# Cosine attention: the copy of the folded matrix goes from VectorE to ScalarE, and the next queries' high and low parts are made one batch later

## The chip, the cores and the metric

The kernel runs on the 8 cores of one Trainium2 chip. Each core runs the same program on its own data; nothing is exchanged. The metric is the device time of the slowest core in microseconds, as the median of several runs.

## The reference, cut to what matters

The model is four layers, each a gated cross attention and a gated feed-forward part, over x of 64 batches x 128 tokens x 128 channels with a context of 64 x 77 x 128. The change touches the attention of layer 1 alone:

```python
Qn, Kn, Vn = layernorm(Q), layernorm(K), layernorm(V)      # K = V = context
q, k, v = split(Qn @ wq), split(Kn @ wk), split(Vn @ wv)   # 16 heads of 64
qn, kn = l2norm(q), l2norm(k)                              # per head
attn = einsum('bhqd,bhkd->bhqk', qn, kn)                   # no softmax
out = einsum('bhqk,bhkd->bhqd', attn, v)
x = Q + out @ wo + bo
h = gelu(layernorm(x) @ w1 + b1)
return x + h @ w2 + b2
```

Since there is no softmax, the order of the products is free: the kernel forms, per batch, the small matrices vᵀk of each head, folds wo into them to one matrix of 1024 x 128 (on the chip 128 partitions x 1024 columns), and multiplies the normed queries by it.

## The kernel before, in words

Every core does the layers 0 and 1 for all 64 batches, and later stages for its own 8. The attention of layer 1 (class CosineAttention) is one stage of that chain. It goes over 16 groups of 4 batches, b = 0 to 3. The engines have queues of their own, written out by hand in the functions pe, act, pool and dve; each queue runs strictly in its order and engines wait for each other by semaphores.

In iteration b of group g TensorE (PE) issues, in this order: the keys' projection of the next batch (L1595 to L1597, "project k"), attend of the batch before (L1643), key_value of this batch (L1609), the next batch's value projection, through_wo of this batch (L1624: the matrix lands in PSUM slot 0), the next batch's query projection, and turn_queries of this batch (L1633). The feed-forward part of the group before is threaded through: its transposes and three of its four first products (L1661) in b = 1, the fourth in b = 2, its last product (mlp step 5, L1668) at the end of b = 3. The transposes of the next group's context (L1562) and queries (L1570) come in b = 2.

ScalarE (ACT) squares the keys and queries out of PSUM (L1735, L1739), copies them to SBUF (L1744, L1749), copies vᵀk (L1767) and the turned queries (L1761), takes the roots for the norms (L1755), and does the scaling of context and queries after their transposes (L1723, L1728), the feed-forward's steps (L1774, L1778) and its Gelu (L1782, in b = 3, with a table load; the next root loads the other table back).

VectorE (DVE) sums the squares (L1932), makes the inverse norms (L1940, L1944), scales the values (L1952, "values"), copies the matrix out of slot 0 into the single buffer ms (L1960, "copy_matrix"), and does the layer norms and residuals. It also splits the next group's scaled context and queries into a high and a low part of TensorE's rounded type (L1923, L1925, "parts"); the query projection in b = 3 waits for the queries' parts. GpSimd (POOL) scales the queries by their inverse norms (L1863).

Three PSUM slots of two banks each are shared: slot 0 holds the keys' projection, then the matrix; slot 1 the query projection, then vᵀk; slot 2 the values' projection, then the turned queries. So the keys' projection two batches ahead waits for the matrix's copy (semaphore ms), through_wo waits for the keys' copy, and turn_queries waits for values (semaphore vs).

Of the kernel before, what the change touches and what calls it, by code (L numbers as in the profile page):

```python
# [20 lines left out]
ACT = mybir.ActivationFunctionType  # L21
# [8 lines left out]
T = 4  # L30
# [17 lines left out]
def wait(eng, sem, value):  # L48

    if value > 0:  # L50
        eng.wait_ge(sem, value)
# [39 lines left out]
class Core:  # L91
# [115 lines left out]
    def pause(k, dve):  # L207

        dve.memset(k.paused[:], 0.0)
# [103 lines left out]
class TurnedAttention:  # L313
# [56 lines left out]
    def pe(a, pe, w):  # L370
# [126 lines left out]
        output(last, T - 1)  # L497

    def act(a, act, w):
        k, s = a.k, a.s  # L500
        misc = k.bank(a.MISC)
# [986 lines left out]
class CosineAttention:  # L1488
# [227 lines left out]
    def act(f, act):  # L1716
        k, s = f.k, f.s
        LT = k.ln_first(f.stage)
        misc = k.bank(f.MISC)

        def context(g):
            act.wait_ge(s["cT"], g.n + 1)
            act.activation(f.cnT[g.u], misc[:, 0:T * S], ACT.Identity, bias=f.bias1[:],  # L1723
                           scale=f.gain1[:]).then_inc(s["cnT"], 1)

        def queries_input(g):
            act.wait_ge(k.s_xT, LT + g.n + 1)
            act.activation(f.QnT[g.u], misc, ACT.Identity, bias=f.bias1[:], scale=f.gain1[:]).then_inc(s["QnT"], 1)  # L1728

        def squares(g, b, what):  # L1730
            m = g.n * T + b
            if what == "k":
                act.wait_ge(s["k"], m + 1)
                wait(act, s["ssk"], m)
                act.activation(f.sq[0][0:S, :], f.slot(0, S), ACT.Square).then_inc(s["sqk"], 1)  # L1735
            else:
                act.wait_ge(s["q"], m + 1)
                wait(act, s["ssq"], m)
                act.activation(f.sq[1], f.slot(1), ACT.Square).then_inc(s["sqq"], 1)  # L1739

        def keys(g, b):
            m = g.n * T + b
            wait(act, s["at"], m - 1)
            act.activation(f.kc[b % 2], f.slot(0, S), ACT.Copy).then_inc(s["kc"], 1)  # L1744

        def queries(g, b):
            m = g.n * T + b
            wait(act, s["qt"], m - 1)
            act.activation(f.qn[b % 2], f.slot(1), ACT.Copy).then_inc(s["qc"], 1)  # L1749

        def norms(g, b, what):
            m = g.n * T + b
            j, n, e = (0, S, "k") if what == "k" else (1, P, "q")
            act.wait_ge(s["ss" + e], m + 1)
            act.activation(f.norm[j][0:n], f.ss[j][0:n], ACT.Sqrt).then_inc(s["n" + e], 1)  # L1755

        def copy_queries(g, b):
            m = g.n * T + b
            act.wait_ge(s["qt"], m + 1)
            wait(act, s["out"], m)  # L1760
            act.activation(f.qts.rearrange("p a b -> p (a b)"), f.slot(2), ACT.Copy).then_inc(s["qts"], 1)  # L1761

        def key_value(g, b):
            m = g.n * T + b
            act.wait_ge(s["at"], m + 1)
            wait(act, s["mm"], m - 1)
            act.activation(f.atb[b % 2].rearrange("p a b -> p (a b)"), f.slot(1)[:, 0:HALF * f.hd],  # L1767
                           ACT.Copy).then_inc(s["atb"], 1)

        def mlp(g, step):  # L1770
            N = g.n
            if step == 0:
                act.wait_ge(s["xT2"], N + 1)
                act.activation(f.xT2, misc, ACT.Identity, bias=f.bias2[:], scale=f.gain2[:]).then_inc(s["xT2s"], 1)  # L1774
            else:
                c = step - 1
                act.wait_ge(s["h"], N * f.mc + c + 1)
                act.activation(f.h[:, c, :], misc, ACT.Identity, bias=f.b1[:, c:c + 1]).then_inc(s["hs"], 1)  # L1778

        def gelu(g):  # L1780
            act.wait_ge(s["hs"], (g.n + 1) * f.mc)
            act.activation(f.h, f.h, ACT.Gelu).then_inc(s["gelu"], 1)  # L1782

        def body(g, has_prev, has_next):
            for b in range(T):
                ahead = (g, b + 1) if b < T - 1 else (g.next(), 0)
                more = b < T - 1 or has_next
                if more:
                    squares(*ahead, "k")
                    keys(*ahead)  # L1790
                key_value(g, b)
                if more:
                    norms(*ahead, "k")
                if b in (1, 2) and has_prev:
                    mlp(g.prev(), 0 if b == 1 else 4)
                if b == 3 and has_prev:
                    gelu(g.prev())
                if b == 1 and has_prev:
                    mlp(g.prev(), 1)
                if b == 2 and has_next:  # L1800
                    context(g.next())
                if more:
                    squares(*ahead, "q")
                if b == 1 and has_prev:
                    mlp(g.prev(), 2)
                if b == 2 and has_next:
                    queries_input(g.next())
                copy_queries(g, b)
                if more:
                    queries(*ahead)  # L1810
                    norms(*ahead, "q")
                if b == 1 and has_prev:
                    mlp(g.prev(), 3)

        k.begin(act, f.stage)
        k.weights_in(act, f.stage)
        act.activation(f.w_parts[0], f.wide[:, 0:3 * f.inner], ACT.Copy).then_inc(s["parts"], 1)
        context(k.first(f.stage))
        queries_input(k.first(f.stage))
        act.wait_ge(k.s_prep, k.prepared(f.stage))  # L1820
        squares(k.first(f.stage), 0, "k")
        keys(k.first(f.stage), 0)
        norms(k.first(f.stage), 0, "k")
        squares(k.first(f.stage), 0, "q")
        queries(k.first(f.stage), 0)
        norms(k.first(f.stage), 0, "q")
        k.over_groups(f.stage, body)
        for step in range(f.mc + 1):
            mlp(k.last(f.stage), step)
        gelu(k.last(f.stage))  # L1830
# [50 lines left out]
    def dve(f, dve):  # L1881
        k, s = f.k, f.s
# [44 lines left out]
        def square_sums(g, b, what):  # L1927

            m = g.n * T + b
            j, n, e = (0, S, "k") if what == "k" else (1, P, "q")  # L1930
            dve.wait_ge(s["sq" + e], m + 1)
            dve.tensor_reduce(f.ss[j][0:n], f.sq[j][0:n].rearrange("p (h d) -> p h d", h=HEADS), AX,  # L1932
                              ALU.add).then_inc(s["ss" + e], 1)

        def inverse_norms(g, b, what):

            m = g.n * T + b
            j, n, e = (0, S, "k") if what == "k" else (1, P, "q")
            dve.wait_ge(s["n" + e], m + 1)
            dve.tensor_scalar(f.norm[j][0:n], f.norm[j][0:n], 1e-12, None, ALU.max).then_inc(s["inv" + e], 1)  # L1940
            dve.wait_ge(s["inv" + e], 2 * m + 1)
            if what == "q":
                wait(dve, s["qn"], m)
            dve.reciprocal(f.inv[j][0:n], f.norm[j][0:n]).then_inc(s["inv" + e], 1)  # L1944
# [8 lines left out]
                              f.slot(2, S).rearrange("p (h d) -> p h d", h=HEADS),  # L1953
                              f.inv[0][0:S].unsqueeze(2).broadcast_to([S, HEADS, f.hd]), ALU.mult).then_inc(s["vs"], 1)

        def copy_matrix(g, b):
            m = g.n * T + b
            dve.wait_ge(s["mm"], m + 1)
            wait(dve, s["out"], m)
            dve.tensor_copy(f.ms.rearrange("p a b -> p (a b)"), f.slot(0)).then_inc(s["ms"], 1)  # L1960

        def sums(g):

            N = g.n
# [39 lines left out]
        def body(g, has_prev, has_next):  # L2004
            for b in range(T):
                ahead = (g, b + 1) if b < T - 1 else (g.next(), 0)
                more = b < T - 1 or has_next
                if more:
                    square_sums(*ahead, "k")
                    inverse_norms(*ahead, "k")  # L2010
                    values(*ahead)
                copy_matrix(g, b)
                if b == 0 and has_prev:
                    sums(g.prev())
                if b == 1 and has_next:
                    inputs(g.next())
                if b == 2 and has_next:
                    parts(g.next(), "c")
                if more:
                    square_sums(*ahead, "q")  # L2020
                if b == 0 and has_prev:
                    norm_sums(g.prev())
                if more:
                    inverse_norms(*ahead, "q")
                if b == 2 and has_next:
                    parts(g.next(), "q")
                if b == 3 and k.two_ahead(g):
                    moments(g.next().next())
                if b == 3 and has_prev:
                    residual(g.prev())  # L2030
# [708 lines left out]
```

## Time and profile before

| | us |
|---|---|
| median of 3 runs | 2150.71 (2149.64 to 2150.73) |
| profiled execution, its own time | 2155.93 |
| its span (core 4, the slowest) | 2154.1 |
| spans of the 8 cores | 2133.8 to 2154.1 |

Over the span PE is busy for 1917.2 us (89%), DVE 1442.2 (67%), ACT 1054.7 (49%), POOL 628.1 (29%). The chain that ended last runs for 53% of the span through PE, 14% through DVE and 6% through ACT. The stage that is changed lies at about 812 to 1580 us of the span. Times in the rows are microseconds from the span's start; PE's weight loads are listed apart as PEld, and they run ahead of their matmuls where nothing holds them.

### The profile page before, as it was taken

Reading aid. Unit: us, or ns where it says so; the run is one execution under the profiler, and the core shown is the slowest. Engines: PE = TensorE matmul, PEld = TensorE weight load, DVE = VectorE, ACT = ScalarE, POOL = GpSimd, SP = SyncE. Lnnn points to the kernel's source line nnn. Section 1 sums busy time; section 2 is a strip of 40 time slices with the busy share of each in tenths; the row PEclk is TensorE's granted clock in tenths of the full one; section 3 lists DMA queues with packets and bytes.
Section 4 is the critical chain, followed back from the end, with each engine's and each line's share of the span. In section 5 each row is a group of like instructions: output and inputs, shape, how many; then the busy total and the mean of one; then the engine's idle time right before and its main releaser. Section 6 shows DMA issues by size and latency. Waiting matters only on the chain.

```text
span 2154.1 us, 48057 instructions; the slowest of 8 cores (2133.8 to 2154.1 us)
## 1 busy us (share of the span) xinstructions
PE 1917.2 (89%) x19508; PEld 1465.3 (68%) x19508; DVE 1442.2 (67%) x3669; ACT 1054.7 (49%) x1595; POOL 628.1 (29%) x650
## 2 busy tenths in 40 slices
PE   6999999879999997999999999999953959578699
PEld 3666666668888885777777777777732336365498
DVE  3777776566666547777777777777638768548444
ACT  2555555434344424666666666666621724324221
POOL 2112211035545453233322223322203026253100
PEclk9999999979999998999999999999975975585599
DMA  6000000054453520000000000000010000210100
GB/s 197 9 9 9 9 12 6 3 129 93 94 107 80 113 47 13 5 4 4 5 7 5 4 5 4 5 5 1 1 40 0 0 18 1 69 42 1 39 1 11
DMA packets 33026, 64.86 MB, mean 30 GB/s; under 512 B 5465, under 2 KB 11464, under 8 KB 32040
## 3 DMA queue, kind: packets, MB, share of 16 engines
q1 hardware_dynamic: 31712, 61.43, 11.4%
q8 instruction: 156, 2.56, 0.5%
q14 instruction: 62, 0.51, 0.1%
q10 hardware_dynamic: 1096, 0.37, 0.1%
HBM read 60.70 MB, written 1.08 MB: 29 GB/s over the span
## 4 chain that ended last, share of the span: by engine, by line
PE 53%; DVE 14%; ACT 6%; issue 4%; POOL 2%; DMA 0%; DVEq 0%; SPq 0%; POOLq 0%; ACTq 0%
PE psum L1237 6%; PE psum L1215 3%; PE psum L1217 3%; PE psum L1643 3%; PE psum L1216 3%; PE psum L1661 3%; PE psum L1595 3%; PE psum L2387 3%; PE psum L1597 3%; PE psum L1596 3%; PE psum L1609 2%; PE psum L793 2%; PE psum L1624 2%; PE psum L2106 2%; PE psum L1633 2%
## 5 line engine op out<-in xcount | busy, mean ns | idle before, releaser
L1863 POOL TENSOR_TENSOR sb_arena<-sb_arena 128x1024 f32<-128x1024 f32 x64 | 122.7, 1917 | 462.4 <-DVE sb_arena L1944 462.4
L1316 POOL TENSOR_TENSOR sb_arena<-sb_arena 128x512 f32<-128x512 f32 x144 | 186.0, 1301 | 211.1 <-DVE sb_arena L1428 133.1
L1428 DVE TENSOR_TENSOR sb_arena<-sb_arena,psum 128x512 f32<-128x512 f32 x160 | 108.4, 685 | 163.7 <-PE psum L1217 114.3
L1932 DVE TENSOR_REDUCE sb_arena<-sb_arena 77x16 f32<-77x1024 f32 (+1 forms) x128 | 154.0, 1203 | 51.0 <-ACT sb_arena L1739 31.2
L1291 ACT ACTIVATE sb_arena<-psum 128x512 f32<-128x512 f32 x160 | 95.7, 598 | 188.5 <-PE psum L1217 185.5
L1595 PE MATMUL psum<-sb_rounded 128*77 128x512 f32 (+1 forms) x384 | 181.8, 474 | 5.6 <-DVE sb_rounded L1925 3.9
L1237 PEld LDWEIGHTS psum<-sb_f_down,sb_arena 128*128 128x128 f32 x1280 | 165.8, 191 | 16.1 <-POOL sb_arena L1316 4.2
L531 ACT ACTIVATE sb_arena<-psum 77x1024 f32<-77x1024 f32 x128 | 130.9, 1024 | 93.5 <-PE psum L418 93.5
L1237 PE MATMUL psum<-sb_f_down,sb_arena 128*128 128x128 f32 x1280 | 168.9, 275 | 0.5 <-POOL sb_arena L1316 0.4
L1596 PE MATMUL psum<-sb_rounded 128*77 128x512 f32 (+1 forms) x384 | 152.3, 397 | 0.0
L1597 PE MATMUL psum<-sb_rounded 128*77 128x512 f32 (+1 forms) x384 | 152.1, 396 | 0.0
L233 POOL TENSOR_TENSOR sb_ln_ve<-sb_ln_mom,sb_eps 128x4 f32<-128x4 f32 x72 | 15.1, 210 | 431.9 <-DVE sb_ln_mom L227 431.9
L1215 PE MATMUL psum<-sb_rounded 128*128 128x512 f32 x320 | 140.6, 439 | 0.0
L1643 PEld LDWEIGHTS psum<-sb_arena 128*128 128x128 f32 x1024 | 122.5, 191 | 16.1 <-issue 10.4
L1643 PE MATMUL psum<-sb_arena 128*128 128x128 f32 x1024 | 126.1, 276 | 2.5 <-ACT sb_arena L1761 1.2
L1217 PE MATMUL psum<-sb_rounded 128*128 128x512 f32 x320 | 128.0, 400 | 0.0
L616 DVE TENSOR_REDUCE sb_arena<-psum 128x8 f32<-128x616 f32 x128 | 101.3, 792 | 38.6 <-PE psum L398 38.6
L1216 PE MATMUL psum<-sb_rounded 128*128 128x512 f32 x320 | 127.2, 397 | 0.0
L249 PE MATMUL psum<-sb_ident,sb_arena 128*128 128x128 f32 x224 | 48.7, 357 | 78.9 <-DVE sb_arena L241 75.9
L241 DVE TENSOR_SCALAR sb_arena<-sb_x,sb_ln_mom,sb_ln_rstd 128x128 f32<-128x128 f32 x288 | 103.7, 444 | 17.8 <-POOL sb_ln_rstd L235 17.8
L398 PE MATMUL psum<-sb_arena 32*128 32x308 f32 x512 | 104.7, 484 | 6.2 <-DVE sb_arena L616 6.2
L1739 ACT ACTIVATE sb_arena<-psum 128x1024 f32<-128x1024 f32 x64 | 65.4, 1022 | 82.9 <-PE psum L1597 82.9
(284 smaller groups left out, 4539.8 us busy)
## 6 DMA issues: line engine op xcount, KB each, us to landing
sb_arena<-f_spread SPq DMA_DIRECT2D x32, 1024.0 KB
sb_arena<-f_spread SPq DMA_DIRECT2D x2, 2048.0 KB
sb_arena<-in_ctx_T_dram SPq DMA_DIRECT2D x20, 154.0 KB, 2.2
sb_arena<-in_ctx_tok_dram SPq DMA_DIRECT2D x16, 154.0 KB
sb_x<-in_x_dram SPq DMA_DIRECT2D x2, 1216.0 KB, 16.2
sb_x_wide<-in_f_w_dram SPq DMA_DIRECT2D x1, 2048.0 KB, 8.1
sb_arena<-in_f_w_dram SPq DMA_DIRECT2D x4, 512.0 KB, 5.3
sb_x<-in_x_dram SPq DMA_DIRECT2D x1, 1152.0 KB, 11.6
```

Source lines behind the costliest of these rows:

```text
L531: act.activation(a.pT[m % 2][:, 2 * hf:2 * hf + 2, :], k.psum[0:S, a.ST[2 * hf]:a.ST[2 * hf] + 2, :], ACT.Exp).then_inc(s["exp"], 1)
L1215: pe.matmul(out, high, f.xh[g.u], start=True, stop=False)
L1216: pe.matmul(out, high, f.xl[g.u], start=False, stop=False)
L1217: return pe.matmul(out, low, f.xh[g.u], start=False, stop=True)
L1237: last = pe.matmul(k.bank(f.Y)[:, t * P:(t + 1) * P], f.h[c % f.ring][:, t * P:(t + 1) * P], w.down[:, c, :], start=(c == 0 and t == 0), s ...
L1316: pool.tensor_tensor(f.h[c % f.ring], f.prod[c % 2], f.spread[g.u][:, c, :], ALU.mult).then_inc(s["h"], 1)
L1595: pe.matmul(bank, high[:, own], w_high[:, cols], start=True, stop=False)
L1596: pe.matmul(bank, high[:, own], w_low[:, cols], start=False, stop=False)
L1597: last = pe.matmul(bank, low[:, own], w_high[:, cols], start=False, stop=True)
L1643: last = pe.matmul(k.bank(f.O)[:, b * P:(b + 1) * P], f.qts[:, p, :], f.ms[:, p, :], start=(p == 0), stop=(p == f.pairs - 1))
L1863: pool.tensor_tensor(q, q, f.inv[1].unsqueeze(2).broadcast_to([P, HEADS, f.hd]), ALU.mult).then_inc(s["qn"], 1)
L1932: dve.tensor_reduce(f.ss[j][0:n], f.sq[j][0:n].rearrange("p (h d) -> p h d", h=HEADS), AX, ALU.add).then_inc(s["ss" + e], 1)
```

## The change

ACT's queue gets copy_matrix, after the key norm's root (and after the Gelu in b = 3, after the first or the last feed-forward step in b = 1 and 2), and DVE's queue loses it. On DVE the parts of the next group's queries, which were the last thing of batch 2, move into batch 3, between the keys' sums and the keys' inverse norms.

```diff
+        def copy_matrix(g, b):                     # in act
+            m = g.n * T + b
+            act.wait_ge(s["mm"], m + 1)
+            wait(act, s["out"], m)
+            act.activation(f.ms.rearrange("p a b -> p (a b)"), f.slot(0), ACT.Copy).then_inc(s["ms"], 1)
...
                 if b == 3 and has_prev:
                     gelu(g.prev())
+                copy_matrix(g, b)
                 if b == 1 and has_prev:
                     mlp(g.prev(), 1)
...
-        def copy_matrix(g, b):                     # in dve
-            m = g.n * T + b
-            dve.wait_ge(s["mm"], m + 1)
-            wait(dve, s["out"], m)
-            dve.tensor_copy(f.ms.rearrange("p a b -> p (a b)"), f.slot(0)).then_inc(s["ms"], 1)
...
                 if more:
                     square_sums(*ahead, "k")
+                if b == 3 and has_next:
+                    parts(g.next(), "q")
+                if more:
                     inverse_norms(*ahead, "k")
                     values(*ahead)
-                copy_matrix(g, b)
...
                 if more:
                     inverse_norms(*ahead, "q")
-                if b == 2 and has_next:
-                    parts(g.next(), "q")
```

## Rows read from the trace of the kernel before

**Rows 1.** Busy time by stretch: PE, PEld, DVE, ACT, POOL, clock
```profile
1116.68:1164.04 47.36, 46.55 (x477) 35.68 (x476) 36.46 (x84) 31.45 (x43) 13.65 (x14) 1.00 0.02 5
```
**Rows 2.** PEld's waits, 900 to 1520: us in total, times, longest
```profile
PEld psum L1633 <- DVE sb_arena L1952: 10.4, 24, 0.7
PEld psum L1624 <- ACT sb_arena L1767: 2.2, 13, 0.2
```
**Rows 3.** PEld in time (start, us, [idle before]): the turn in batches 0, 3, 2
```profile
1161.82 0.31 PEld L1633 LDWEIGHTS psum<-sb_ident,sb_arena 128*128 128x128 f32 x3 [0.69 <-DVE sb_arena L1952]
1163.01 0.14 PEld L1595 LDWEIGHTS psum<-sb_rounded 128*77 128x77 f32 x1 [0.34 <-issue]
...
1149.28 3.65 PEld L1668 LDWEIGHTS psum<-sb_x_w,sb_arena 128*128 128x128 f32 x32 [0.58 <-ACT sb_arena L1782]
...
1138.03 0.91 PEld L1633 LDWEIGHTS psum<-sb_ident,sb_arena 128*128 128x128 f32 x8
1138.91 0.15 PEld L1595 LDWEIGHTS psum<-sb_rounded 128*77 128x77 f32 x1
```
**Rows 4.** ACT in time, batches 3 and 0
```profile
1141.40 1.03 ACT L1735 ACTIVATE sb_arena<-psum 77x1024 f32<-77x1024 f32 x1
...
1143.81 0.60 ACT L1767 ACTIVATE sb_arena<-psum 128x512 f32<-128x512 f32 x1 [0.47 <-PE psum L1609]
1145.78 0.22 ACT L1755 ACTIVATE sb_arena<-sb_arena 77x16 f32<-77x16 f32 x1 [1.37 <-DVE sb_arena L1932]
...
1149.14 0.99 ACT L1739 ACTIVATE sb_arena<-psum 128x1024 f32<-128x1024 f32 x1
1150.04 1.01 ACT L1761 ACTIVATE sb_arena<-psum 128x1024 f32<-128x1024 f32 x1
...
1161.60 1.03 ACT L1739 ACTIVATE sb_arena<-psum 128x1024 f32<-128x1024 f32 x1 [1.63 <-PE psum L1597]
```
**Rows 5.** DVE in time, batches 3 and 0
```profile
1144.54 1.20 DVE L1932 TENSOR_REDUCE sb_arena<-sb_arena 77x16 f32<-77x1024 f32 x1
...
1146.57 1.22 DVE L1952 TENSOR_TENSOR sb_arena<-psum,sb_arena 77x1024 f32<-77x1024 f32 x1
...
1153.52 0.17 DVE L1940 TENSOR_SCALAR sb_arena<-sb_arena 128x16 f32<-128x16 f32 x1 [2.13 <-ACT sb_arena L1755]
...
1160.55 1.22 DVE L1952 TENSOR_TENSOR sb_arena<-psum,sb_arena 77x1024 f32<-77x1024 f32 x1
1161.69 1.21 DVE L1960 COPY sb_arena<-psum 128x1024 f32<-128x1024 f32 x1
```
**Rows 6.** The queries' parts, the POOL row beside them, the first group's
```profile
1141.94 0.36 DVE L1923 CAST sb_rounded<-sb_arena 128x512 fp32r<-128x512 f32 x1
1142.17 1.90 POOL L1863 TENSOR_TENSOR sb_arena<-sb_arena 128x1024 f32<-128x1024 f32 x1 [9.61 <-DVE sb_arena L1944]
1142.34 2.28 DVE L1925 TENSOR_TENSOR sb_rounded<-sb_arena,sb_rounded 128x512 fp32r<-128x512 f32 x1
...
825.90 0.69 DVE L1925 TENSOR_TENSOR sb_rounded<-sb_arena,sb_rounded 128x512 fp32r<-128x512 f32 x1
```
**Rows 7.** PEld, the query projection of batch 3
```profile
1146.27 0.19 PEld L1595 LDWEIGHTS psum<-sb_rounded 128*128 128x128 f32 x1 [0.17 <-issue]
```
**Rows 8.** Batch 2: through_wo, context, squares, PE's transposes, and attend in batch 3
```profile
1135.17 1.10 PE L1624 MATMUL psum<-sb_x_wide,sb_arena 64*64 64x128 f32 x32
1135.28 0.61 ACT L1723 ACTIVATE sb_arena<-psum,sb_x_ln_b,sb_x_ln_g 128x308 f32<-128x308 f32 x1 [0.96 <-PE psum L1562]
...
1137.91 1.03 ACT L1739 ACTIVATE sb_arena<-psum 128x1024 f32<-128x1024 f32 x1 [2.02 <-PE psum L1597]
...
1137.71 0.60 PE L1570 MATMUL psum<-sb_ident,sb_arena 128*128 128x128 f32 x4
...
1140.63 1.86 PEld L1643 LDWEIGHTS psum<-sb_arena 128*128 128x128 f32 x16 [0.54 <-issue]
```
**Rows 9.** ACT's idle time in batch 1 ahead of the feed-forward's step
```profile
1124.09 0.69 ACT L1778 ACTIVATE sb_arena<-psum,sb_x_b 128x512 f32<-128x512 f32 x1 [1.22 <-PE psum L1661]
```

## The prediction

> **What bounds the kernel now.** I read the busy times by stretch first. One group of the changed stage takes 47.36 us, and PE is busy for 46.55 of them; DVE (36.46) and ACT (31.45) have room, and the granted clock is 1.00, the upper level of 2.4 GHz [rows 1]. So PE bounds the stage, and only PE's waiting can be won. The second view is what PE's weight loads waited for: the turn of the queries (L1633) waits for the scaled values (L1952), and through_wo for the copy of vᵀk (L1767), a little in each group [rows 2]. The third is the order of time. My sample runs from batch 2 of group 6 to batch 1 of group 7; 13 groups (1 to 13, those with one group before and two behind) have this pattern.
>
> There I measure PE's waits against batch 2, where nothing holds it: from the turn's first load to the next block's first it takes 1138.91 - 1138.03 = 0.88 us, of which 0.03 is idle. In batch 3 the product behind the turn (L1668) has 0.58 idle before it, on the Gelu (L1782): 0.55 of waiting. In batch 0 the distance is 1163.01 - 1161.82 = 1.19: 0.31 of waiting, which the profile calls "issue". It is the matrix's copy on DVE, which ended at 1161.69 + 1.21 = 1162.90, 0.11 before that load; the keys' projection waits for it. And the turn of batch 0 itself began at 1161.82 because the values ended at 1160.55 + 1.22 = 1161.77 [rows 3, 5].
>
> Those values end a chain, and the chain is what I price. It leaves PE with the queries of batch 2, which ACT squares at 1137.91, and goes through ACT to the keys' squares (1141.40 to 1142.43). These wait for DVE's sum (1144.54 to 1145.74). Then ACT takes the root at 1145.78, loads the Gelu's table, runs the Gelu, squares at 1149.14, copies, takes the queries' root, and DVE works from 1153.52 to the values at 1160.55 [rows 4, 5, 8]. ACT idled 1.37 ahead of the root at 1145.78: DVE was late because it was making the queries' parts, from 1141.94 to 1144.62 [rows 4, 6].
>
> **The parts' move.** In batch 3 the sum now comes first. It starts when the squares are done, near 1142.45, instead of 1144.54, and ends near 1143.65. ACT's next hold is the copy of vᵀk, which waits for PE and starts at 1143.81. A row's successor starts about 0.1 before its end (0.99 long, but 0.90 apart), so the root comes at 1144.3 instead of 1145.78, and all behind it 1.48 earlier [rows 4].
>
> The price is that the parts stand ahead of the keys' inverse norms. The subtraction took 2.28 while POOL's L1863 ran (1142.17 to 1144.07), and 0.69 in the first group without it; the cast takes 0.40 [rows 6]. Begun at 1143.6, the parts meet only the last half microsecond of L1863. By the short price they end near 1145.0; by the long one at 1143.6 + 0.40 + 2.28 = 1146.28. I take the short one, as L1863 is all but over. PE wants the parts at 1146.27 [rows 7]: 1.2 to spare, or a wait under 0.1. The values started 1146.57 - 1146.00 = 0.57 behind the keys' root [rows 4, 5], and would now start as long behind the parts: they end near 1146.8 or 1148.05, where they ended at 1147.79 before. So the turn of batch 3 comes up to 0.1 earlier (PE is hardly ready before) or up to 0.26 later. Neither touches the chain, as ACT reaches the turned queries only at about 1149.5.
>
> The Trainium skill ("SBUF — State Buffer", § "Who interferes with whom") says that a VectorE instruction with both inputs in SBUF contends with GpSimd's reads and that the later one fully blocks. The two lengths of L1925 agree. By that rule the short price holds; were 2.28 the subtraction's own length, the long one.
>
> **The copy on ACT.** The trace has no ACT copy out of slot 0, but rows of this shape out of PSUM: 0.99 to 1.03 long, 0.90 apart [rows 4]. DVE's took 1.21 [rows 5]. Bounds 0.90 and 1.21; I take 0.90, from the same engine and shape.
> - Batch 3: it stands right behind the Gelu, its matrix long ready, so on the chain: +0.90. The chain gains 1.48 - 0.90 = 0.58.
> - Batch 0: it stands behind the keys' root, ahead of squares before which ACT idled 1.63 for PE [rows 4]. Free, and it ends about 1.5 us before DVE's copy did, so PE's 0.31 go too. Without that idle time it would cost up to 0.90 before the squares.
> - Batch 1: ACT idled 1.22 ahead of L1778 [rows 9]; 0.90 fits.
> - Batch 2 is tight. through_wo ends at 1135.17 + 1.10 = 1136.27, so copy at 1136.31, context (L1723, before at 1135.28) at 1137.21, done at 1137.82, ACT free at 1137.7, 0.2 before the squares' 1137.91. But PE's transposes at 1137.71 wait for the context: +0.2 on PE. Behind them PE waits anyway, for the turned queries: attend's load at 1140.63 had 0.54 idle before it [rows 8]. Absorbed. Queued behind the new wait on ACT are the context (for DVE's context parts) and the squares (for DVE's sum); the parts can end 0.5 later before they touch the sum.
>
> DVE loses four copies of 1.14 each (1160.55 to 1161.69 is that spacing). In batch 3 this brings nothing, as ACT is the chain. In batch 0 it brings the sums of the group before, and the queries' root behind them, 1.14 earlier on top of the 0.58; that root held up ACT's copy of vᵀk, for which PE waited 0.17 a time (2.2 over 13) in batch 1 [rows 2]. I count the 0.17. No DMA moves; SP's load of the next context waits for the normed context, which comes earlier.
>
> **The sum.** PE wins 0.55 at the Gelu and up to 0.1 at the turn of batch 3, so it reaches the turn of batch 0 about 0.6 early; the values are 0.58 early. The later decides: 0.58. Then 0.31, then 0.17: 1.06 a group, 13.8 for 13 groups. For group 0 (no Gelu, but a copy's wait of the same kind) I count 0.6, for group 14 (no moments on DVE, so only the Gelu's wait) 0.7, for group 15 nothing: 15.1 us together. The profiled execution goes from 2155.93 to 2140.8. The median lies 5.2 below it, so 2150.71 - 15.1 = 2135.6. The later stages wait for this one's end and move with it.
>
> **The rivals.**
> - A. ACT hands part of it back. For: batch 2 has only 0.2 of margin, and the copy could cost 1.21. Then the squares start 0.1 late there, and batch 3 gains 1.48 - 1.21 = 0.27: 0.27 + 0.31 - 0.1 = about 0.5 a group, 6.5 us, 2144.2. Against: ACT's rows of this shape stand 0.90 apart.
> - B. More goes than I count: attend's wait in batch 3 (up to 0.5) as well, 1.5 a group, 21 us: 2129.7. Against: it hangs on ACT's work before the root, which the change doesn't shorten.
> - C. Slower: the root in batch 3 doesn't come ahead (because it is vᵀk's copy that holds it, and PE serves that later), and the matrix's copy puts 0.90 on the chain to the values of batch 0. A group costs 0.90 - 0.31 = 0.6, 8 us: 2158.7. It turns from gain to loss where the root advances by less than 0.90 - 0.31 - 0.17 = 0.42 instead of 1.48. Against: the squares are ready at 1142.43, and vᵀk's copy began 1.97 before the root [rows 4].
> - D. It doesn't do what it says: PE is busy for 98% of the group, and its waits merely change their names. 2150.7. Against: they are gaps between rows, not shares.
>
> **How the numbers follow.** Forecast 60% (2131 to 2140), A 20% (2140 to 2148), B 8%, C 7%, D 5%. The predicted time is 2135.6. The range reaches from B (2127) to most of A (2147). A difference under 0.2% (4.3 us) can't be told from none. Faster than that: 60 + 8 + nearly all of A = 0.87. Within: D and the end of A, 0.06. Slower: 0.07.
>
> **What would show it.** A group takes 46.3 us. In batch 3 the root follows L1767 with no wait for DVE, L1925 on 128x512 takes 0.7, L1668 has no wait for L1782. In batch 0 L1595 follows its turn by 0.88, and the turn still waits for L1952, though earlier. The new copy on ACT lasts 1.02. In batch 2 L1570 waits some 0.2 for L1723. I am wrong if the root stays where it is, if PE waits for L1925 in batch 3, or if the queries' squares in batch 2 start behind an ACT row instead of PE.

## The result, and the profile after

The changed kernel takes 2139.61 us (median of 6 runs, from 2137.98 upward; in two of them, 2310.94 and 2347.16, the cores of one die ran slower, and such runs are left out of the ratio). Its time is 0.994 of the kernel before, 95% interval 0.9923 to 0.9958: 12.9 us less, between 9.0 and 16.6. The forecast was 2135.6 us, that is 15.1 less. The measured time lies 0.4 us inside the upper end of the band (2131 to 2140) that the prediction gave to its own forecast.

The stage alone can be read far more sharply: a given group takes the same time on all eight cores to within 0.07 us. I measure from the stage's first L1595 to the first weight load of its last block of L1668. On core 4 that is 773.7 us before and 762.3 after; the eight cores show 11.2 to 11.6 less. The other 1 to 2 us of the 12.9 are less than the width of the ratio's interval, and I give them no cause.

Busy times of the page after:

```profile
span 2137.3 us, 48057 instructions; the slowest of 8 cores (2121.8 to 2137.3 us)
PE 1899.3 (89%) x19508; PEld 1456.6 (68%) x19508; DVE 1354.1 (63%) x3605; ACT 1113.5 (52%) x1659; POOL 627.1 (29%) x650
```

One group after, columns as in [rows 1]. All rows after in this section are of core 2, the slowest there, where those before were of core 4:

```profile
1108.38:1154.85 46.47, 46.22 (x477) 35.70 (x476) 30.93 (x82) 35.37 (x47) 13.64 (x14) 1.00 0.02 5
```

The group is 46.47 us long instead of 47.36. PE is busy for 46.22 of it, so of 0.8 us in which it idled 0.25 are left. DVE has lost 5.5 us and ACT has gained 3.9. The group after is shorter by far less than either figure, and busy shares alone don't say by what.

What PE's weight loads waited for, 900 to 1510, after (us in total, times, longest), beside [rows 2]:

```profile
PEld psum L1633 <- DVE sb_arena L1959: 8.6, 13, 0.8
PEld psum L1570 <- ACT sb_arena L1723: 6.2, 13, 0.5
```

The turn waits for the values (now L1959) once a group instead of twice, and there is a new wait of the queries' transposes for the context. The wait of L1668 for the Gelu is gone from the list.

The same places in order of time, weight loads after, beside [rows 3]. Batches 2 and 3 first, then batch 0:

```profile
1129.46 0.42 PEld L1570 LDWEIGHTS psum<-sb_ident,sb_arena 128*128 128x128 f32 x4 [0.48 <-ACT sb_arena L1723]
1132.18 1.86 PEld L1643 LDWEIGHTS psum<-sb_arena 128*128 128x128 f32 x16 [0.28 <-issue]
1137.83 0.19 PEld L1595 LDWEIGHTS psum<-sb_rounded 128*128 128x128 f32 x1 [0.17 <-issue]
1139.11 1.03 PEld L1633 LDWEIGHTS psum<-sb_ident,sb_arena 128*128 128x128 f32 x8
1140.11 3.65 PEld L1668 LDWEIGHTS psum<-sb_x_w,sb_arena 128*128 128x128 f32 x32
1152.58 0.86 PEld L1633 LDWEIGHTS psum<-sb_ident,sb_arena 128*128 128x128 f32 x8 [0.64 <-DVE sb_arena L1959]
1153.40 0.15 PEld L1595 LDWEIGHTS psum<-sb_rounded 128*77 128x77 f32 x1
1154.85 0.74 PEld L1643 LDWEIGHTS psum<-sb_arena 128*128 128x128 f32 x6 [0.27 <-issue]
```

In batch 0 the keys' projection follows its turn by 0.82 where it was 1.19. The next block, attend, now idles 0.27: it starts 0.11 after ACT's copy of the queries turned just before, L1761, has ended.

ACT and DVE after, from the queries' squares of batch 2 to the values of batch 0, beside [rows 4, 5, 6]:

```profile
1129.46 1.02 ACT L1739 ACTIVATE sb_arena<-psum 128x1024 f32<-128x1024 f32 x1
1134.01 1.22 DVE L1939 TENSOR_REDUCE sb_arena<-sb_arena 77x16 f32<-77x1024 f32 x1 [0.43 <-ACT sb_arena L1735]
1135.15 0.76 DVE L1930 CAST sb_rounded<-sb_arena 128x512 fp32r<-128x512 f32 x1
1135.36 0.60 ACT L1767 ACTIVATE sb_arena<-psum 128x512 f32<-128x512 f32 x1 [0.47 <-PE psum L1609]
1135.86 0.20 ACT L1755 ACTIVATE sb_arena<-sb_arena 77x16 f32<-77x16 f32 x1
1135.94 0.69 DVE L1932 TENSOR_TENSOR sb_rounded<-sb_arena,sb_rounded 128x512 fp32r<-128x512 f32 x1
1137.37 1.92 ACT L1788 ACTIVATE sb_arena<-sb_arena 128x2048 f32<-128x2048 f32 x1
1139.19 1.00 ACT L1774 ACTIVATE sb_arena<-psum 128x1024 f32<-128x1024 f32 x1
1140.10 1.01 ACT L1739 ACTIVATE sb_arena<-psum 128x1024 f32<-128x1024 f32 x1
1144.25 0.22 ACT L1755 ACTIVATE sb_arena<-sb_arena 128x16 f32<-128x16 f32 x1
1151.31 1.22 DVE L1959 TENSOR_TENSOR sb_arena<-psum,sb_arena 77x1024 f32<-77x1024 f32 x1
```

The root (L1755, 1135.86) follows L1767 by 0.50, where it was 1.97. The new copy L1774 stands behind the Gelu and costs 0.91 until the next start. From the squares (L1739 at 1129.46) to the queries' root (L1755 at 1144.25) it is now 14.79 us and was 15.36: the chain is 0.57 shorter.

### The profile page after: what moved, and what is told of

The parts are those of the page before. It is cut to its first block, busy times and chain, and to the rows that moved or that the text cites. A ratio compares the mean times of both kernels' runs of the same rounds, so it can differ in the third digit from the quotient of the medians.

```text
span 2137.3 us, 48057 instructions; the slowest of 8 cores (2121.8 to 2137.3 us)
## 1 busy us (share of the span) xinstructions
PE 1899.3 (89%) x19508; PEld 1456.6 (68%) x19508; DVE 1354.1 (63%) x3605; ACT 1113.5 (52%) x1659; POOL 627.1 (29%) x650
## 4 chain that ended last, share of the span: by engine, by line
PE 55%; DVE 13%; ACT 6%; issue 4%; POOL 2%; DMA 1%; SPq 0%; DVEq 0%; POOLq 0%; ACTq 0%
PE psum L1237 6%; PE psum L1643 4%; PE psum L1215 3%; PE psum L1217 3%; PE psum L1216 3%; PE psum L1661 3%; PE psum L1595 3%; PE psum L2388 3%; PE psum L1609 3%; PE psum L1596 2%; PE psum L1597 2%; PE psum L1633 2%; PE psum L793 2%; PE psum L1624 2%; PE psum L2107 2%
## 5 line engine op out<-in xcount | busy, mean ns | idle before, releaser
L1595 PE MATMUL psum<-sb_rounded 128*77 128x512 f32 (+1 forms) x384 | 182.2, 475 | 3.9 <-DVE sb_rounded L1932 3.9
L249 PEld LDWEIGHTS psum<-sb_ident,sb_arena 128*128 128x128 f32 x224 | 32.2, 177 | 97.8 <-issue 74.6
```

The lines of the kernel that those rows point to most:

```text
L1595: pe.matmul(bank, high[:, own], w_high[:, cols], start=True, stop=False)
```

## The experiments

Theory 1 is that of the prediction: what counts is the chain that leaves PE in batch 2, goes through ACT, and was late because DVE summed the keys' squares behind the queries' parts; ACT's copy lengthens it. Theory 2 is the simple reading of the change: DVE is relieved of four copies, and that is the gain. "A group" is the distance between the first weight loads of L1668 in successive groups, on core 4; the mean is over the 13 distances between group 1 and group 14, with the two ends here as first and last row of each kernel:

Before:
```profile
913.73 3.65 PEld L1668 LDWEIGHTS psum<-sb_x_w,sb_arena 128*128 128x128 f32 x32 [0.57 <-ACT sb_arena L1782]
1528.31 3.65 PEld L1668 LDWEIGHTS psum<-sb_x_w,sb_arena 128*128 128x128 f32 x32 [0.57 <-ACT sb_arena L1782]
```
After:
```profile
907.58 3.65 PEld L1668 LDWEIGHTS psum<-sb_x_w,sb_arena 128*128 128x128 f32 x32
1511.78 3.65 PEld L1668 LDWEIGHTS psum<-sb_x_w,sb_arena 128*128 128x128 f32 x32
```

These are 614.58 / 13 = 47.28 and 604.20 / 13 = 46.48. All kernels together (the stage as above):

| kernel | group, mean | stage | ratio to before (95%) |
|---|---|---|---|
| before | 47.28 | 773.7 | |
| after | 46.48 | 762.3 | 0.994 (0.9923 to 0.9958) |
| copy alone | 47.84 | 780.8 | 1.0022 (1.0005 to 1.004) |
| parts alone | 46.23 | 759.2 | 0.9932 (0.9907 to 0.9956) |
| parts first in batch 2 | 46.23 | 759.1 | 0.9926 (0.9897 to 0.9956) |
| GpSimd short | 46.22 | 759.0 | none (one run) |
| after, DVE copies in batch 3 | 46.10 | 757.4 | 0.9935 (0.9909 to 0.9961) |
| after, context first | 46.47 | 762.2 | 0.9944 (0.9925 to 0.9963) |
| after, DVE copies in batch 0 | 46.76 | 766.1 | 0.9959 (0.9934 to 0.9983) |
| after, three edits | 45.80 | 753.0 | 0.9892 (0.9869 to 0.9916) |

The ratios of neighbours overlap; the groups don't, and my verdicts go by the groups.

**The copy alone.**
```diff
 # after, but in dve:
-                if b == 3 and has_next:
-                    parts(g.next(), "q")          # ahead of inverse_norms(k)
...
+                if b == 2 and has_next:
+                    parts(g.next(), "q")          # where they were
```


> The copy alone goes to ACT; the queries' parts stay at the end of batch 2. Yardstick: a group takes 47.34 us before (L1668 to L1668, mostly) and 46.48 after. Theory 1 (the chain through ACT decides, and DVE's late sum of the keys' squares is what the change cured): the root in batch 3 still comes 1.97 us behind L1767, the copy adds 0.90 to the chain behind the Gelu, batch 0 gives back about 0.3 at the keys' projection: a group takes about 47.9 to 48.0, the kernel is some 8 us slower than before. Theory 2 (what helped is that DVE lost four copies): a group takes 46.9 or less, the kernel is 5 us or more faster than before.

Measured: 10 of 13 groups at 47.93 to 47.97, mean 47.84; the kernel is 0.22% (4.7 us) slower where some 8 us were expected, the stage 7.0 us longer. ACT in batch 3, in order of time:

```profile
1138.18 0.60 ACT L1767 ACTIVATE sb_arena<-psum 128x512 f32<-128x512 f32 x1 [0.47 <-PE psum L1609]
1140.15 0.22 ACT L1755 ACTIVATE sb_arena<-sb_arena 77x16 f32<-77x16 f32 x1 [1.37 <-DVE sb_arena L1939]
1141.68 1.92 ACT L1788 ACTIVATE sb_arena<-sb_arena 128x2048 f32<-128x2048 f32 x1
1143.51 1.00 ACT L1774 ACTIVATE sb_arena<-psum 128x1024 f32<-128x1024 f32 x1
1144.41 1.01 ACT L1739 ACTIVATE sb_arena<-psum 128x1024 f32<-128x1024 f32 x1
```

The root still comes 1.97 behind L1767 and the squares start 0.90 later behind it. Relieving DVE of 4.6 us a group by itself costs 0.6 us a group. Theory 2 falls. The size is that of rival C of the prediction (0.6 a group); its cause is not, as here the root stays late behind DVE's sum and not behind vᵀk's copy.

**The parts alone.**
```diff
 # before, in dve:
                     square_sums(*ahead, "k")
+                if b == 3 and has_next:
+                    parts(g.next(), "q")
+                if more:
                     inverse_norms(*ahead, "k")
...
-                if b == 2 and has_next:
-                    parts(g.next(), "q")
```


> The parts alone move into batch 3; DVE keeps all four copies. Theory 1: the root follows L1767 by 0.5 and nothing is added to ACT, so the chain gains 1.48; then PE itself holds the turn of batch 0 (about 1.0 earlier than before), and the copy wait in batch 0 goes too, as the copy is 1.5 earlier. A group takes about 46.1 to 46.2, less than after the change; the kernel is some 15 us faster than before and 4 faster than after. Theory 2: without the relief of DVE most of the gain is missing, 46.9 or more a group. L1925 on 128x512 takes 0.7 in both.

Measured: 46.20 to 46.23 a group but one of 46.41, stage 14.6 us shorter than before. That is the group of theory 1, and 3.1 us of stage better than the whole change. The list of PE's waits has one row left of the turn's wait for the values:

```profile
PEld psum L1633 <- DVE sb_arena L1952: 0.3, 1, 0.3
```

So the values no longer hold PE. But one step of the expectation missed: the copy wait in batch 0 didn't go.

```profile
1099.81 1.21 DVE L1960 COPY sb_arena<-psum 128x1024 f32<-128x1024 f32 x1
1099.94 0.97 PEld L1633 LDWEIGHTS psum<-sb_ident,sb_arena 128*128 128x128 f32 x8
1101.13 0.14 PEld L1595 LDWEIGHTS psum<-sb_rounded 128*77 128x77 f32 x1 [0.23 <-issue]
```

The keys' projection follows its turn by 1.19 as before, 0.11 after the copy's end: the turn came as much earlier as the copy did. On balance the four copies moved to ACT take back 0.25 a group.

**The parts in the same batch, but ahead of the inverse norms.**
```diff
 # before, in dve, batch 2:
+                if b == 2 and has_next:
+                    parts(g.next(), "q")
                 if more:
                     inverse_norms(*ahead, "q")
-                if b == 2 and has_next:
-                    parts(g.next(), "q")
```


> The kernel before, with the queries' parts of batch 2 ahead of the queries' inverse norms instead of behind them, all copies on DVE. DVE idles 1.38 us there, and GpSimd's scaling hasn't begun. Theory 1 (GpSimd's L1863 held the subtraction): L1925 on 128x512 takes 0.69 instead of 2.28, cast and subtraction fit into the idle time, the root in batch 3 follows L1767 by 0.5, a group takes 46.1 to 46.2. Were 2.28 its own length, the inverse norms would be 1.2 late and the sum of the keys as late as before: a group takes 47.3 or more.

Measured: 46.20 to 46.23 again, but one group of 46.43. DVE in order of time:

```profile
1133.05 0.42 DVE L1923 CAST sb_rounded<-sb_arena 128x512 fp32r<-128x512 f32 x1
1133.50 0.69 DVE L1925 TENSOR_TENSOR sb_rounded<-sb_arena,sb_rounded 128x512 fp32r<-128x512 f32 x1
1134.51 0.18 DVE L1940 TENSOR_SCALAR sb_arena<-sb_arena 128x16 f32<-128x16 f32 x1 [0.31 <-ACT sb_arena L1755]
1135.40 1.22 DVE L1932 TENSOR_REDUCE sb_arena<-sb_arena 77x16 f32<-77x1024 f32 x1 [0.43 <-ACT sb_arena L1735]
```

The parts fit into the time that DVE spent waiting for ACT's root; the inverse norms (L1940) have 0.31 of idle time before them where they had 1.38, and the sum waits for the squares, not for DVE. All of the gain of the parts alone is to be had by exchanging two neighbours, with no work on another engine.

**Is it GpSimd that held the subtraction?** The instruction beside it, GpSimd's scaling of a group's last queries, is cut to 1 of 16 heads (the other heads of these queries stay unscaled); all else is as before.
```diff
+            hs = 1 if b == 3 else HEADS
-            pool.tensor_tensor(q, q, f.inv[1]...broadcast_to([P, HEADS, f.hd]), ALU.mult)
+            pool.tensor_tensor(q[:, 0:hs, :], q[:, 0:hs, :], f.inv[1][:, 0:hs]...broadcast_to([P, hs, f.hd]), ALU.mult)
```


> The kernel before, but GpSimd scales only 1 of the 16 heads of the last batch's queries in each group (the others stay unscaled), the instruction that ran beside the parts' subtraction. If GpSimd's reads hold the subtraction, L1925 on 128x512 takes 0.69 instead of 2.28 and nothing else is needed: a group takes the 46.2 us that the parts' move alone gave, instead of 47.34. If 2.28 has another cause (the two rounded operands, where the instruction stands), it stays 2.28 and a group takes 47.3.

Measured, DVE's two parts at their old place behind the inverse norms:

```profile
1092.04 0.36 DVE L1924 CAST sb_rounded<-sb_arena 128x512 fp32r<-128x512 f32 x1
1092.43 0.69 DVE L1926 TENSOR_TENSOR sb_rounded<-sb_arena,sb_rounded 128x512 fp32r<-128x512 f32 x1
```

The subtraction takes 0.69, and a group 46.18 to 46.22 in 12 of 13, with nothing of the order changed. The kernel before shows it by itself, too, in one group (4), where GpSimd came late:

```profile
1048.81 0.69 DVE L1925 TENSOR_TENSOR sb_rounded<-sb_arena,sb_rounded 128x512 fp32r<-128x512 f32 x1
1048.94 2.32 POOL L1863 TENSOR_TENSOR sb_arena<-sb_arena 128x1024 f32<-128x1024 f32 x1 [9.91 <-DVE sb_arena L1944]
```

The subtraction started first and took 0.69; L1863 took 2.32 instead of 1.90, and this group and the next took 46.60 and 46.94 where the usual one takes 47.33: 1.12 less together. So 1.6 us of DVE in each of the other groups was the wait for GpSimd, and it was worth about 1.1 us of the group.

**The copy in batch 3 back on DVE.**
```diff
 # after, in act:
-                copy_matrix(g, b)
+                if b not in (3,):
+                    copy_matrix(g, b)
 # in dve, behind values(*ahead):
+                if b in (3,):
+                    copy_matrix(g, b)
```


> The changed kernel, but in batch 3 DVE copies the matrix, where it idles 2.83 us; ACT copies in batches 0 to 2. Theory 1: the 0.90 on the chain goes, PE takes over at the turn of batch 0 (0.21 of its own idle time there is all there is): a group takes 46.2 to 46.3 instead of 46.48, the kernel is 2 to 4 us faster than after. Theory 2 (DVE's load counts): 46.5 or more.

Measured: 46.07 in most groups, 0.4 less than after and below the 46.2 to 46.3 expected. The turn's wait for the values fell from 8.6 us over 13 to one of 0.5. Against the parts alone (46.21 in the usual group) 0.14 is left. From the turn of batch 0 to L1609 it is 4.42 here and 4.52 there, so most of it is the copy wait in batch 0, which ACT's copy cures in part. Of the 0.25 that the four copies cost together, then, batch 3 costs 0.38 and the other three bring 0.13.

**What the new wait in batch 2 costs.**
```diff
 # after, in act:
                     gelu(g.prev())
+                if b == 2 and has_next:
+                    context(g.next())
                 copy_matrix(g, b)
...
-                if b == 2 and has_next:
-                    context(g.next())
```


> The changed kernel with ACT scaling the context before it copies the matrix in batch 2, so that PE's transposes of the queries (L1570) no longer wait 0.48 for it. If that wait is absorbed by attend's wait in batch 3, as predicted, a group stays at 46.48 (within 0.05) and attend's idle time grows from 0.28 back to 0.54; if it is paid, a group falls to 46.2 or less.

Measured: 46.45 to 46.47 in 10 of 13 groups (the others are 46.82, 46.11 and 46.63), mean 46.47. Weight loads in order of time:

```profile
1077.06 0.59 PEld L1570 LDWEIGHTS psum<-sb_ident,sb_arena 128*128 128x128 f32 x4
1077.62 0.91 PEld L1633 LDWEIGHTS psum<-sb_ident,sb_arena 128*128 128x128 f32 x8
1080.21 1.86 PEld L1643 LDWEIGHTS psum<-sb_arena 128*128 128x128 f32 x16 [0.54 <-issue]
```

L1570's idle time is gone and attend's is back at 0.54: absorbed, as predicted. The groups of 46.82 and 46.11 follow each other, and the first of them shows how thin the margin of the parts at their new place is:

```profile
1035.61 3.30 POOL L1870 TENSOR_TENSOR sb_arena<-sb_arena 128x1024 f32<-128x1024 f32 x1 [10.68 <-DVE sb_arena L1951]
1036.73 0.41 DVE L1930 CAST sb_rounded<-sb_arena 128x512 fp32r<-128x512 f32 x1
1037.17 2.28 DVE L1932 TENSOR_TENSOR sb_rounded<-sb_arena,sb_rounded 128x512 fp32r<-128x512 f32 x1
1039.51 0.19 PEld L1595 LDWEIGHTS psum<-sb_rounded 128*128 128x128 f32 x1 [0.28 <-DVE sb_rounded L1932]
```

GpSimd's instruction was 3.30 long instead of 1.90, the subtraction took the long price of the prediction, and PE waited 0.28 for the parts. The same group of the run before (DVE copies in batch 3) does it too. What made the row 3.30 long stays open.

**What the copy wait in batch 0 is worth.**
```diff
 # after, in act:
-                copy_matrix(g, b)
+                if b not in (0,):
+                    copy_matrix(g, b)
 # in dve, behind values(*ahead):
+                if b in (0,):
+                    copy_matrix(g, b)
```


> The changed kernel with DVE copying the matrix in batch 0 only. The keys' projection then waits for that copy again: from the turn of batch 0 to it 1.19 us instead of 0.82, of which 0.11 comes back since attend behind it has waited for ACT's turned queries. A group takes 46.7 to 46.75 instead of 46.48, some 3 us of kernel. If the copy wait in batch 0 were worth nothing, 46.5.

Measured: 46.74 to 46.78, mean 46.76: 0.28 above after. That is the value of ACT's copy in batch 0 in the changed kernel, where the prediction had 0.31.

**Three edits together.** DVE copies in batch 3, the context goes first in batch 2, and ACT copies the turned queries of batch 2 before it scales the next queries:
```diff
 # in act, besides the first two edits:
+                copy_queries(g, b)
                 if b == 2 and has_next:
                     queries_input(g.next())
-                copy_queries(g, b)
```


> The changed kernel with three edits: DVE copies the matrix in batch 3, ACT scales the context before the copy in batch 2, and ACT copies the turned queries of batch 2 before it scales the next group's queries. The last edit should end the turned queries' copy 0.26 earlier, which attend in batch 3 waits for. With PE holding the chain everywhere else: a group takes 45.8 us instead of 46.48 (46.07 with the first edit alone), the kernel is some 8 us faster than after. If attend's wait isn't for the turned queries, a group takes 46.07.

Measured: 45.77 to 45.83 a group, stage 9.3 us shorter than after and 20.7 shorter than before, ratio 0.9892 to before. ACT and PE in order of time:

```profile
1074.88 1.03 ACT L1739 ACTIVATE sb_arena<-psum 128x1024 f32<-128x1024 f32 x1 [0.54 <-PE psum L1597]
1076.18 1.03 ACT L1761 ACTIVATE sb_arena<-psum 128x1024 f32<-128x1024 f32 x1 [0.28 <-PE psum L1633]
1077.33 1.86 PEld L1643 LDWEIGHTS psum<-sb_arena 128*128 128x128 f32 x16 [0.27 <-issue]
```

L1761 starts 1.30 behind the squares instead of 1.58 (1129.46 to 1131.04 in the changed kernel), and attend, which starts 0.12 after L1761's end in both, idles 0.27 instead of the 0.54 that it has where only the context goes first. The group is 0.30 shorter than with the first edit alone (46.10 to 45.80). The second and the third edit weren't run apart on that kernel, so the 0.30 belongs to both. This kernel beats the one before and the changed one.

## Why the prediction was right, and where it missed

By its own steps, for a usual group (47.34 before, 46.47 after, so 0.87 where 1.06 was forecast):

- The root in batch 3 was to come 1.48 earlier: 1.97 - 0.50 = 1.47 measured.
- The copy on ACT costs 0.90 on the chain: 0.91. The chain gains 0.58: 0.57. This is the deciding term, and the runs of each half show both parts of it.
- The parts by the short price: 0.69, and 0.76 for a cast that had to wait for the rest of L1863. Right for the usual group; the run with GpSimd cut short shows that L1863 made the long price. In group 4 of the changed kernel GpSimd came 0.30 later and the cast took 1.05, 0.29 longer.
- PE on its way to the turn of batch 0: 0.55 was counted at the Gelu and up to 0.1 at the turn of batch 3, as "PE is hardly ready before". Mis-split: PE had been idle for 0.36 ahead of that turn, and it now comes 1.28 behind the query projection's first load (1137.83 to 1139.11) where it was 1.58 (1146.27 to the row below), so 0.30. L1668 follows it by 1.00 where it was 1.43, so 0.43. The yardstick of 0.88 came from batch 2 and was too short for batch 3. The sum is 0.73 for 0.65, and nothing hangs on it, as the values (0.57 earlier) come later and decide.

```profile
1147.85 0.85 PEld L1633 LDWEIGHTS psum<-sb_ident,sb_arena 128*128 128x128 f32 x8 [0.36 <-DVE sb_arena L1952]
```

- Batch 2 is tight but ACT isn't late: the squares started 1.71 behind the query projection's first load in both kernels (1136.20 to 1137.91 before, 1127.75 to 1129.46 after). L1570 idles 0.48 where some 0.2 was forecast, and attend's idle time falls by 0.26 (0.54 to 0.28): absorbed by attend, as the run with the context first shows. Right, with the wait of PE a little larger.
- PE's 0.31 in batch 0: the wait went (0.37 of distance), but attend behind it had been covered by it and now idles 0.27 for ACT's turned queries. The step named that kind of wait for batch 3 and didn't ask for it in batch 0. From the turn to L1609 it is 0.26 less; the run that undoes it says 0.28. Mis-sized by 0.05. (On the kernels in which the values don't hold the turn, the copies of batches 0 to 2 together are worth only 0.13.)
- The 0.17 at through_wo in batch 1: missed. Its weight load idles 0.17 after as before, now as "issue":

```profile
1113.43 0.86 PEld L1624 LDWEIGHTS psum<-sb_x_wide,sb_arena 64*64 64x64 f32 x32 [0.17 <-issue]
```

  It was no wait for ACT though the view named ACT. Between L1609 and the first L1661 of batch 1 the change gave 0.04 (4.14 before, 4.10 after). Together 0.57 + 0.26 + 0.04 = 0.87.
- The count: 13 groups alike. Before the change two of them were not, the one of 46.60 (GpSimd late) and the next of 46.94; so 13 groups gave 10.4 us, 0.80 each, and not 13.8. My sample group, 47.55 from turn to turn, was 0.2 longer than the usual one, which I didn't check. (After the change one group of 46.61 stands out by 0.14.)
- The ends: up to group 1's L1668 the stage is 1.1 shorter (0.6 counted for group 0), and from group 14's on it is the same to 0.03 us where 0.7 was counted. That is partly a matter of where the distances begin and end: the Gelu's wait of group 1 lies ahead of the first distance, that of group 14 inside the last. Both ends together gave 1.1 where 1.3 was counted.

The forecast of 15.1 us in the stage stands against 11.4. Of the 3.7 between them, 13 times 0.19 = 2.5 come from the two terms in batches 0 and 1, 0.9 from the uneven groups and 0.2 from the ends. The mechanism held; these terms and the count were too large. Rival A (ACT hands part back, 6.5 us) is further off than the forecast, and its grounds didn't occur: the copy stands 0.91 ahead of the next start and not 1.21, and the squares of batch 2 aren't late. B's gain (attend's wait in batch 3) didn't come, as argued; the last experiment took half of that wait away.

## What to carry to other kernels

Price the halves of a change apart. Here one half was worth 1.05 us a group and the other cost 0.25 on top of it and 0.6 alone, and the sum looked like success. Before moving work to another engine, ask of a long row whether it is working or waiting: the same instruction stood in the trace at 0.69 and at 2.28, and exchanging it with its neighbour on the same engine gave more, by the groups, than the whole change (46.23 against 46.48). And when PE is busy for 98% of a period, take the distances between its blocks, not the idle time that a view ascribes to a block, as what can be won.

## What the runs showed of the hardware

- A VectorE subtraction of two SBUF operands begun 0.17 us into a GpSimd instruction of 1.90 ended 0.55 after it (1142.34 + 2.28 = 1144.62, against 1144.07) [rows 6]. As it takes 0.69 alone, most of its work was done after GpSimd's end; that it stood still until then is what this looks like, and the rows don't show the inside of it. The cast, which has one SBUF input, waited as well: 0.76 instead of 0.36, with its end 0.29 after GpSimd's, and 1.05 in the group in which GpSimd was 0.30 later. The Trainium skill ("SBUF — State Buffer", § "Who interferes with whom") counts a cast among the instructions that can enter a two-port mode and then contend with GpSimd; the trace agrees.
- The order of start matters: begun 0.13 before GpSimd's, the same subtraction took 0.69 and GpSimd's instruction 2.32 instead of 1.90. It can't always be read from the rows: in the group with GpSimd's 3.30, that row had been open for 1.12 us when the cast began, and the cast still took 0.41.
- The idle time of 0.17 before through_wo's weight load, which the view put down to ACT's L1767, stayed although L1767 after the change ended 1.07 us ahead of it (1111.77 + 0.59 against 1113.43). An earlier L1767 doesn't win it.
- Why GpSimd started 0.30 us later (0.53 behind the cast's start instead of 0.23) in that one group of the kernel before, no run tells. All eight cores have it, and the same group of the changed kernel too.
